# Perceiver cross-attention block: chunk loop turned into a loop over pairs of chunks

## What was changed

The loop steps over pairs of chunks (a, b). TensorE's order in a pair is: scores 0 and 1 of a, values of a, scores 2 and 3 of a, values of b, scores 0 and 1 of b, keys of a+2, scores 2 and 3 of b, keys of b+2, sums of a, sums of b. The weights of even chunks go to four further tiles that lie in the mixer's b_w and c_w, so these two are loaded later. c_hi and c_lo have four tiles each instead of two, and ScalarE rounds the contexts of the chunks a+4 and b+4 at the end of a pair. VectorE and the DMA queue follow in the same order. At the start the loads of the chunks 4 and 5 come before the shift row is copied, the value projection of chunk 1 moves into the first pair, and GpSimd no longer waits for the shift row before it loads its weights. The last chunk (48) is worked alone.

```diff
@@ -89,8 +89,8 @@
         raw = [sb(f"raw{i}", [P, DC, CK]) for i in range(2)]
-        c_hi = [sb(f"c_hi{i}", [P, DC, CK], F32R) for i in range(2)]
-        c_lo = [sb(f"c_lo{i}", [P, DC, CK], F32R) for i in range(2)]
+        c_hi = [sb(f"c_hi{i}", [P, DC, CK], F32R) for i in range(4)]
+        c_lo = [sb(f"c_lo{i}", [P, DC, CK], F32R) for i in range(4)]
         k_hi = [sb(f"k_hi{i}", [P, 2, CK], F32R) for i in range(2)]
@@ -126,6 +126,8 @@
         d_par = sb("d_par", [P, IC])
+        probs += [w[:, 2 * i:2 * i + 2, :].rearrange("p e n -> p (e n)").rearrange("p (h q) -> p h q", q=NQ)
+                  for w in (b_w, c_w) for i in range(2)]
         out_w = sb("out_w", [P, IC, D])
@@ -281,17 +283,22 @@
         def peeled(c):
-            return Chunk(c, c % 2, c // 2 + 1, c)
-
-        def over_chunks(eng, step, looped=lambda: None):
-
-            step(peeled(0))
-            with eng.Fori(0, (NCH - 5) // 2) as n:
-                step(Chunk(2 * n + 1, 1, n + 1))
-                step(Chunk(2 * n + 2, 0, n + 2))
+            return Chunk(c, c % 4, c // 2 + 1, c)
+
+        def probs_of(k, i):
+
+            return probs[i] if k.par or k.number == LAST else probs[4 + i]
+
+        def over_pairs(eng, step, single, looped=lambda: None):
+
+            step(peeled(0), peeled(1))
+            with eng.Fori(0, (NCH - 9) // 4) as n:
+                step(Chunk(4 * n + 2, 2, 2 * n + 2), Chunk(4 * n + 3, 3, 2 * n + 2))
+                step(Chunk(4 * n + 4, 0, 2 * n + 3), Chunk(4 * n + 5, 1, 2 * n + 3))
             looped()
-            for c in range(NCH - 4, NCH):
-                step(peeled(c))
+            for c in (NCH - 7, NCH - 5, NCH - 3):
+                step(peeled(c), peeled(c + 1))
+            single(peeled(LAST))
@@ -359,9 +366,6 @@
             load_context(peeled(3))
-            sp.wait_ge(rows_ready, 1)
-            sp.wait_ge(scored, 4)
-            load_shift(shift_in)
             for i in range(2):
@@ -374,22 +378,30 @@
                     sp.dma_start(to[:, :], A[name]).then_inc(mixer_in, 16)
-                for to, name in ((dt_w, "dt_w"), (b_w, "b_w"), (c_w, "c_w"), (out_w, "out_w")):
+                for to, name in ((dt_w, "dt_w"), (out_w, "out_w")):
                     sp.dma_start(to[:, :, :], A[name]).then_inc(mixer_w_in, 16)
...
                 sp.dma_start(out_bias[:, 1, :], row_on_all("down_bias")).then_inc(ffn_in, 16)
-
-            def step(k):
-                if k.has(4):
-                    load_context(k.later(4))
-                if k.has(2):
-                    stack_k(k.later(2))
-                if k.number == LAST - 2:
-                    load_late()
-
-            over_chunks(sp, step)
+                sp.wait_ge(weighed, 4 * LAST - 4)
+                for to, name in ((b_w, "b_w"), (c_w, "c_w")):
+                    sp.dma_start(to[:, :, :], A[name]).then_inc(bc_w_in, 16)
+
+            def step(a, b):
+                for k in (a, b):
+                    if k.has(4):
+                        load_context(k.later(4))
+                if a.has(2):
+                    stack_k(a.later(2))
+                if a.number == 0:
+                    sp.wait_ge(rows_ready, 1)
+                    sp.wait_ge(scored, 8)
+                    load_shift(shift_in)
+                if b.has(2):
+                    stack_k(b.later(2))
+
+            over_pairs(sp, step, lambda k: load_late())
@@ -459,7 +471,7 @@
                 wait_from(pe, v_ready, k.c, k, 1)
-                times_wv(k.par).then_inc(v_done, 1)
+                times_wv(k.part).then_inc(v_done, 1)
@@ -475,18 +487,18 @@
-            def times_probs(par, i, begin=False):
+            def times_probs(par, i, p, begin=False):
...
                     last = pe.matmul(acc[32 * (h % 4):32 * (h % 4) + VW, 2 * g + h // 4, :],
-                                     v_sb[par][:, t, 8 * g + h, :], probs[i][:, h, :],
+                                     v_sb[par][:, t, 8 * g + h, :], p[:, h, :],
                                      start=(begin and h < 4), stop=False, skip_group_check=True)
...
             def weigh(k, i, begin=False):
-                times_probs(k.par, i, begin).then_inc(weighed, 1)
+                times_probs(k.par, i, probs_of(k, i), begin).then_inc(weighed, 1)
@@ -562,40 +574,54 @@
             project_k(peeled(1))
-            pe.wait_ge(wv_split, 1)
-            project_v(peeled(0))
             pe.wait_ge(q_stacked, 16 * (STACK - 1) * Q_PARTS)
...
                 score(peeled(0), i)
-            project_v(peeled(1))
+            pe.wait_ge(wv_split, 1)
+            project_v(peeled(0))
             pe.wait_ge(max_read, 1)
...
-            def step(k):
-                if k.number != 0:
-                    for i in (0, 1):
-                        pe.wait_ge(exped, 4 * k.c + i - 1)
-                        score(k, i)
-                if k.has(2):
-                    project_k(k.later(2))
-                for i in (2, 3):
+            def scores_of(k, two):
+                for i in two:
                     pe.wait_ge(exped, 4 * k.c + i - 1)
                     score(k, i)
-                if k.has(2):
-                    project_v(k.later(2))
+
+            def sums_of(k):
                 pe.wait_ge(v_ready, k.c + 1)
...
                     weigh(k, i, begin=(k.number == 0 and i == 0))
-                if k.number == 0:
+
+            def step(a, b):
+                if a.number != 0:
+                    scores_of(a, (0, 1))
+                    project_v(a)
+                scores_of(a, (2, 3))
+                project_v(b)
+                scores_of(b, (0, 1))
+                if a.has(2):
+                    project_k(a.later(2))
+                scores_of(b, (2, 3))
+                if b.has(2):
+                    project_k(b.later(2))
+                sums_of(a)
+                sums_of(b)
+                if a.number == 0:
                     pe.wait_ge(shift_in, 16 * Q_PARTS)
+            def single(k):
+                scores_of(k, (0, 1))
+                project_v(k)
+                scores_of(k, (2, 3))
+                sums_of(k)
+
             hinted = []
-            over_chunks(pe, step, lambda: hinted.append(pe.mark_branch_hint_location()))
+            over_pairs(pe, step, single, lambda: hinted.append(pe.mark_branch_hint_location()))
             keep_warm(4, k_ps[0][:, :, :].rearrange("p g n -> p (g n)"))
@@ -677,6 +703,7 @@
             pe.wait_ge(z_tanhed, 1)
+            pe.wait_ge(bc_w_in, 32)
             for w, to, done in ((b_w, b_ps, b_done), (c_w, c_ps, c_done)):
@@ -722,12 +749,12 @@
                 act.wait_ge(raw_in[k.par], 16 * k.nth)
-                wait_from(act, k_done, k.c - 1, k, 2)
-                wait_from(act, v_done, k.c - 1, k, 2)
-                act.activation(c_hi[k.par][:, :, :], raw[k.par][:, :, :], ACT.Copy).then_inc(split_hi, 1)
-
-            def exp_scores(i, shift_at=None):
-                to, ps = probs[i][:, :, :].rearrange("p h q -> p (h q)"), scores[i % 2][:, :]
+                wait_from(act, k_done, k.c - 3, k, 4)
+                wait_from(act, v_done, k.c - 3, k, 4)
+                act.activation(c_hi[k.part][:, :, :], raw[k.par][:, :, :], ACT.Copy).then_inc(split_hi, 1)
+
+            def exp_scores(i, p, shift_at=None):
+                to, ps = p[:, :, :].rearrange("p h q -> p (h q)"), scores[i % 2][:, :]
                 if shift_at is None:
@@ -761,20 +788,31 @@
-            def step(k):
-                for i in range(4):
+            def weights_of(k, two):
+                for i in two:
                     act.wait_ge(scored, 4 * k.c + i + 1)
-                    if k.number != 0:
+                    if k.number == LAST:
                         act.wait_ge(weighed, 4 * k.c + i - 3)
-                    exp_scores(i, shift[:, 0:1] if k.number == 0 else None).then_inc(exped, 1)
-                    if i == 0 and k.number == 0:
-                        high_context(k.later(3))
-                    if i == 1 and k.has(2):
-                        k_high(k.later(2))
-                if k.has(4):
-                    high_context(k.later(4))
-
-            over_chunks(act, step)
+                    elif k.number not in (0, 1):
+                        act.wait_ge(weighed, 4 * k.c + i - 7)
+                    exp_scores(i, probs_of(k, i), shift[:, 0:1] if k.number in (0, 1) else None).then_inc(exped, 1)
+
+            def step(a, b):
+                weights_of(a, (0, 1))
+                if a.number == 0:
+                    high_context(b.later(2))
+                weights_of(a, (2, 3))
+                weights_of(b, (0, 1))
+                if a.has(2):
+                    k_high(a.later(2))
+                weights_of(b, (2, 3))
+                if b.has(2):
+                    k_high(b.later(2))
+                for k in (a, b):
+                    if k.has(4):
+                        high_context(k.later(4))
+
+            over_pairs(act, step, lambda k: weights_of(k, range(4)))
```

(72 more changed lines are left out.)

## What the kernel has to compute

```python
q = _split_heads(query @ Wq.T + bq)        # query: layernorm of x, 128 x 256
k = _split_heads(key @ Wk.T + bk)          # key = value = ctx_1024, 12544 x 256
v = _split_heads(value @ Wv.T + bv)
energy = jnp.einsum('bhqd,bhkd->bhqk', q, k) / jnp.sqrt(jnp.asarray(HEAD_DIM, q.dtype))
attn = jax.nn.softmax(energy, axis=-1)
x = jnp.einsum('bhqk,bhkd->bhqd', attn, v)
x = x.transpose(0, 2, 1, 3).reshape(query.shape[0], -1, D_MODEL)
return x @ Wo.T + bo
```

## Baseline

| what | value |
|---|---|
| median of 3 runs | 403.45 us (402.91 to 406.1) |
| profiled execution | 404.62 us, its span 402.8 us |
| TensorE busy (PE) | 383.8 us, 95% of the span |
| ScalarE busy (ACT) | 273.8 us, 68% |
| VectorE busy (DVE) | 207.7 us, 52% |
| GpSimd busy (POOL) | 334.3 us, 83% |
| PE busy in 24 to 40 us | 11.61 of 16 us, granted clock 0.82 |
| PE busy in 100 to 200 us | 100.00 of 100 us, granted clock 1.00 |
| one chunk in the middle of the loop (sums at 203.70 and 210.48) | 6.78 us |
| the loop's last sums end | about 360 us |

### One profiled run, no edit

The page is one execution under the profiler, slowest core; times in us unless marked ns, Lnnn a source line. Parts: engine busy times, 40 slices in busy tenths (PEclk is TensorE's granted clock), DMA queues, the critical chain, the costliest instruction groups (busy, mean ns, idle before and its releaser), DMA issues.

```text
span 402.8 us, 13561 instructions
## 1 busy us (share of the span) xinstructions
PE 383.8 (95%) x5368; PEld 358.0 (89%) x5368; DVE 207.7 (52%) x300; ACT 273.8 (68%) x391; POOL 334.3 (83%) x243
## 2 busy tenths in 40 slices
PE   8685999999999999999999999999999999988987
PEld 6585999999999999999999999999999999876876
DVE  6631467345544845543448357435734566126873
ACT  4354586877777777778686868686768686763751
POOL 5114999999999999999999999999999999998100
PEclk9987999999999999999999999999999999999999
DMA  6729467596565665756567496555583854594000
GB/s 176 247 62 338 138 233 260 209 318 231 208 189 220 240 207 210 264 165 242 189 218 253 138 299 229 188 220 213 192 273 143 292 198 186 185 395 161 0 2 13
DMA packets 36191, 82.06 MB, mean 204 GB/s; under 512 B 5392, under 2 KB 6816, under 8 KB 33104
## 3 DMA queue, kind: packets, MB, share of 16 engines
q1 hardware_dynamic: 32464, 59.10, 41.7%
q0 software_dynamic: 3424, 22.24, 16.6%
q10 hardware_dynamic: 288, 0.52, 0.4%
HBM read 42.78 MB, written 0.13 MB: 107 GB/s over the span
## 4 chain that ended last, share of the span: by engine, by line
PE 86%; DVE 5%; DMA 4%; SPq 1%; issue 1%; ACT 1%; ACTq 0%; DVEq 0%
PE scores L468 25%; PE acc L483 22%; PE k_ps L437 16%; PE v_ps L454 16%; DMA k_stack<-k_lo 3%; DMA raw<-ctx_dram 1%; PE acc L535 1%; ACT probs L732 1%; PE acc L507 1%; PE k_ps L705 1%; PE scores L668 1%; PE scores L698 1%; SPq L247 1%; DVE probs L1081 1%; DVE top L971 1%
## 5 line engine op out<-in xcount | busy, mean ns | idle before, releaser
L732 ACT ACTIVATE probs<-scores 128x1024 f32<-128x1024 f32 x192 | 186.2, 1027 | 76.8 <-PE scores L468 76.8
L468 PE MATMUL scores<-q_stack,k_stack 128*128 128x256 f32 x784 | 117.1, 292 | 8.2 <-ACT probs L732 6.2
L468 PEld LDWEIGHTS scores<-q_stack,k_stack 128*128 128x128 f32 x784 | 101.4, 190 | 19.2 <-issue 11.7
L887 DVE TENSOR_TENSOR c_lo<-raw,c_hi 128x512 fp32r<-128x512 f32 x49 | 97.7, 1995 | 6.4 <-ACT c_hi L727 6.4
L1239 POOL TENSOR_TENSOR prod<-down_y,stage_w 128x1024 f32<-128x1024 f32 x40 | 97.3, 2454 | 1.3 <-DMA stage_w<-down_w_dram 0.3
L1239 POOL TENSOR_TENSOR prod<-up_y,stage_w 128x1024 f32<-128x1024 f32 x40 | 97.2, 2454 | 0.9
L483 PE MATMUL acc<-probs,v_sb 128*32 128x128 f32 x3136 | 96.4, 275 | 0.0
L483 PEld LDWEIGHTS acc<-probs,v_sb 128*32 128x32 f32 x3136 | 83.1, 110 | 6.5 <-issue 0.2
L905 DVE TENSOR_TENSOR v_sb<-v_ps,bv 128x512 f32<-128x512 f32 x49 | 33.9, 691 | 100.2 <-PE acc L483 100.2
L893 DVE SCALAR_TENSOR_TENSOR k_lo<-k_ps,bk,k_hi 128x256 fp32r<-128x256 f32 x98 | 42.8, 478 | 58.1 <-ACT k_hi L715 57.8
L1244 POOL TENSOR_TENSOR up_y<-prod 128x512 f32<-128x512 f32 x40 | 54.7, 1387 | 1.6
(11 more groups left out here) (161 smaller groups left out, 307.8 us busy)
## 6 DMA issues: line engine op xcount, KB each, us to landing
k_stack<-k_hi SPq DMA_DIRECT2D x96, 256.0 KB, 2.5
raw<-ctx_dram SPq DMA_DIRECT2D x49, 256.0 KB, 2.8
k_stack<-k_lo SPq DMA_DIRECT2D x49, 256.0 KB, 2.6
stage_w<-up_w_dram POOLq DMA_DIRECT2D x10, 1024.0 KB, 6.1
stage_w<-down_w_dram POOLq DMA_DIRECT2D x10, 1024.0 KB, 6.6
up_y<-w_exp_dram SPq DMA_DIRECT2D x2, 512.0 KB, 4.5
down_y<-w_con_dram POOLq DMA_DIRECT2D x2, 512.0 KB, 6.0
in_w<-in_w_dram SPq DMA_DIRECT2D x1, 1024.0 KB, 8.0
```

The source lines that it names most:

```text
L468: last = pe.matmul(scores[i % 2][:, j * 2 * NQ:(j + 1) * 2 * NQ], k_stack[par][:, j, g, t * TK:(t + 1) * TK], q_stack[:, :, j, g, :], star ...
L732: return act.activation(to, ps, ACT.Exp, scale=DH ** -0.5)
L887: return dve.tensor_tensor(c_lo[par][:, :, :], raw[par][:, :, :], c_hi[par][:, :, :], ALU.subtract)
```

## Expected

The prediction took TensorE to set the pace between 40 and 352 us, one chunk taking 6.78 us. Its sum was 403.45 - 7.7 + 3.5 + 2 - 5 + 1 = 397.3 us, range 390.5 to 403.5.

## Timing with the edit

The edit cost 10.5% of the run time.

The kernel after the change takes 446.11 us (median of 4 runs, 444.1 to 448.62) against 403.18 us before in the same comparison: ratio 1.105, 95% interval 1.0972 to 1.1128. It is slower by 43 us. The profiled execution took 446.85 us, its span is 445.0 us.

The account below looks back on a forecast made before the run.

Parts of the forecast that it names:

- the strongest way to a slower kernel: In the pairs: key copies meeting stage loads take 7.64 us, half of 24 pairs wait 1.5 us; 18 us, near 413 us.
- late copies: Even chunks' key copies that meet a stage_w load will sometimes be late for their use; 2 us lost.
- its 5.2 us: Even chunk's keys, projection to use: rounding, two issues and a 2.5 us copy need about 5.2 of some 6 us.
- Merging the sums: Sums in the loop: one group per pair saves 0.32 us, over 24 pairs 7.7 us gained.
- The wait for v_ps: Second value projection of each pair, v_ps staying single: 0.1 to 0.2 us late, about 3.5 us over 24 pairs.
- The start: TensorE's 4.39 us wait at the start: loading chunks 4 and 5 first, with more products before it, gains 5 us.
- The end: Last key copy: about 5 us cover instead of 8, but last value projection fills two waits; 1 us lost on balance.

## Looking back

### Why the prediction was wrong

**The cause.** The change took away the time in which a late key copy was hidden, and the stage loads of GpSimd make a key copy late in about every second pair. In the new order the even chunk's keys are projected about 6 us before they are needed; a copy issued just behind a 1 MB load of butterfly weights lands 6.8 to 8.7 us after its issue instead of 2.5 us. In the loop the scores then wait 3.0 us on the average, twelve times, 36.3 us together, and behind seven of these waits TensorE runs at a granted clock of 0.5, the lower of its two levels, for some microseconds: its busy time is 12.0 us longer than with small loads, for the same products. With those loads cut from 1 MB to 64 KB and nothing else changed the kernel fell from 446.1 to 404.6 us. With the loads whole and each key projection moved forward in its pair, with the work of ScalarE and VectorE that follows it, it took 405.0 us. The kernel before gained only 1.6 us from the same cut of the loads.

**What was right.** The prediction said that copies meeting such a load would sometimes come too late, and that the even chunk had about 6 us. It named as the strongest way to a slower kernel that half of the pairs wait. That is what happened: it counted 18 us of waiting, the loop's waits measured 36.3 us, and the kernel became 43 us slower. The forecast itself went the other way, to 397.3 us.

**The step that failed.** The sum put 2 us on late copies. It took the median of 2.5 us as the copy's time, although the trace had a row with 7.64 us at the end of the loop, beside a stage load and other weights. A median over 49 copies says nothing of the copies that meet a load that comes every 16.5 us. Such copies stood in the middle of the loop too: ten of the 49 copies of k_lo in the kernel before took 6.4 to 9.1 us, all of them issued within about 2 us behind a stage load, and TensorE waited for none of the eight between 45 and 345 us. The prediction used the 7.64 us for its way to a slower kernel, at 1.5 us a wait; its own terms give more: 2.7 us from the keys' projection to the copy's issue (its 5.2 us less the 2.5 us of the copy) and 7.64 us on the way, against 6 us of cover, is a wait of 4.3 us. The largest measured one is 5.3 us.

**What even the way to a slower kernel left out.** It counted the waits and not the clock behind them. In the trace after the change a stretch of 3.6 us behind a wait has a granted clock of 0.56, and the same eight score loads take 1.78 us instead of 1.01 us. Another wait, of 3.45 us, was followed by a clock of 1.00 and eight loads in 1.00 us, so the price of a wait differs by up to 2.5 us (pairs of 19.2 and 16.7 us behind waits of 3.44 and 3.45 us). Busy time of TensorE rose by 12.0 us against the kernel with small loads, for the same 5368 products. Nor did the prediction ask what a wait does to the next meeting. A held pair with the lower clock and the pair behind it took 32.1 to 33.6 us, two periods of the loads 32.8 us, and nine copies of even chunks came 0.5 to 1.5 us behind a load; with the keys moved forward and pairs of 13.5 us only four came within 2 us. That the waits kept the loop in step with the loads is read from these times and not tested by itself.

**The gain that did not come.** Even with nearly all late copies gone or covered the kernel is no faster than before (404.6 and 405.0 us against 403.7 us), where 12.7 us of gains less 4.5 us of costs had been counted on.
- Merging the sums: 0.32 us per pair less 0.15 us for the second value projection, which waits for the single v_ps. Together 0.17 us. In stretches that nothing disturbed a pair took 13.45 us against 13.56 us before, so 0.11 us per pair, 2.5 us in the loop where 4.2 us had been counted. The wait for v_ps was sized well (0.15 to 0.22 us per pair).
- The start: 5 us counted. The scores of chunk 2 begin at 35.67 us after the change and at 42.67 us before, but with one more pair of value projections (2.8 us) still to do: 4.2 us. Part of it is the clock of that one execution before, 0.50 from 36 to 40 us. With small loads the same point stands at 39.10 us before the change and 35.71 us after it, with a light GpSimd as well at 39.42 and 34.36 us: 0.6 and 2.3 us gained in the same way of counting.
- The end: 1 us of loss counted. In front of the last chunk's scores TensorE waited 1.87 us for the key copy, where it had waited 0.49 us before the change; with small loads it waited 2.25 us.
- A new wait took part of the rest. c_lo on VectorE takes 0.68 us alone and up to 5.8 us while GpSimd multiplies. Before, such a c_lo was hidden. In the pair order it delays a value add or a key projection by 0.5 to 1.8 us; these waits are 5.1 us of the loop with small loads and 5.3 us with the keys moved forward. Taking most of GpSimd's work away as well removed them but for 0.2 us, and the time went from 404.6 to 401.3 us, which is not clear of the noise. The kernel before took 401.5 us with the same two cuts: even then the pair order is no faster. Some waits for copies stayed, three of four beside loads of GpSimd's; the cause of the fourth is open.

The Trainium skill, "SBUF — State Buffer", section "Who interferes with whom", says that a VectorE instruction with two SBUF inputs contends with a GpSimd instruction that reads SBUF, and calls the port pair that they share an exclusive lock. The trace agrees in that the two did not run together: with the keys moved forward a c_lo whose record begins at 237.21 us ended at 242.6 us, 0.6 us after GpSimd's two products of 237.38 to 242.08 us. Which of the two had the port first it does not show. For the copies, the Trainium skill, "DMA: Bandwidth & Descriptors", section "Issuing engines are not separate DMA queues", says that DMAs of the sync engine and of GpSimd run on the same 16 engines and interleave. This agrees with the 6.9 us that a key copy took beside a stage load at 218.5 us.

### What to carry to other kernels

A new order is judged by the slack it leaves to each transfer, and a transfer's time by its slowest cases: look up what it takes when it meets the other queue's periodic load, and how often the two periods meet, with and without the wait that a meeting brings. A wait in front of TensorE can cost more than its length, since the products behind it may run at the lower clock; here about 0.4 us more for each us waited (12.0 us of busy time for 31.8 us of waits for copies, the kernel after against the same with small loads). And an engine with idle time can still be late for one operation: with small loads, and with the keys moved forward, VectorE was 53 to 54% busy and held TensorE up by 0.5 to 1.8 us with single operations of over 5 us.

### What was unexpected of the hardware

- Key copies (256 KB as the profile counts them) took 2.3 us at best, 2.5 us at the median before the change, and those of k_lo took 6.3 to 9.1 us when issued within about 2 us behind a 1 MB load from the other queue.
- Of two waits of TensorE, of 3.44 and 3.45 us, the first was followed by a granted clock of 0.50 and the second by 1.00.
- A load of 64 KB spread over 128 partitions by GpSimd took 3.3 to 3.6 us to land at the median, half or more of the 5.6 to 6.6 us of a load of 1 MB in three of the kernels with whole loads.
- The subtraction c_lo took from 0.67 us to between 5.2 and 5.8 us in each kernel with a busy GpSimd.
